# Second cross-attention in a chain with more steps between its stages, bias and key projections moved, residual fused, and identity multiplications during the scatter and the gather

## The edit

Eight edits, all in the part described above:

- The chain of the second cross-attention gets more steps between its stages: TensorE transposes three half units behind the scores instead of two, and weighs the values six instead of four; VectorE combines two behind instead of one, and takes the finished output away over two iterations instead of one; ScalarE copies the transposed tile four behind instead of three.
- Ahead of the loop three items of keys and values are projected instead of six. The third, the values of batch 0, comes behind the query projections, through bank 5. The other three are projected inside the loop.
- The residual add after the affine norm is gone: the second step of the norm adds into X directly, and the row ffn_b2 is added to X earlier, ahead of the wait for the scatter.
- The row proj_b is added to X inside the loop, in four pieces, instead of ahead of it. The small operations on the decays move into the loop too.
- TensorE multiplies the identity with itself 100 times after the gates are transposed, and 12 times after the products with bb2 (the scatter).
- It does so 88 times after the second item of keys, and 12 times between the first two and the next two tiles that are transposed (the gather).
- In the two self-attentions one ScalarE deviation step comes after the extract instead of before it.

```diff
 ROUND_AT = {24: 0, 28: 1, 32: 2, 36: 3}
 REST_AT = {26: 0, 30: 1, 34: 2, 38: 3}
+BIAS_AT = {42: 0, 44: 1, 46: 2, 48: 3}
+BIAS_END = 50
+GAP_SCATTER, GAP_LAND, GAP_GATHER, GAP_NORM = 100, 12, 88, 12
 SQUARE_AT = {56: 0, 58: 1, 60: 2}
 QUARTER = WIDTH // 4
...
 def kv_first(maps):
 
-    return [(b, m) for b in range(2) for m in range(maps)] + [(b, "v") for b in range(maps)]
+    return [(b, m) for b in range(3 - maps) for m in range(maps)] + [(0, "v")]
 
...
     b, n = divmod(j, 2 * C)
     item = {1: (b + 1, 0), 2: (b + 1, 1), 3: (b, "v")}.get(n)
-    return [item] if item and 2 <= item[0] < B else []
+    return [item] if item and item != (0, "v") and item[0] < B else []
 
...
             ln = [0]
 
-            def transpose_tokens(h, wait=True):
+            def transpose_tokens(h, wait=True, between=None):
 
                 for t in range(h * TILES // 2, (h + 1) * TILES // 2):
+                    if between and t % (TILES // 2) == 2:
+                        between()
                     pe.wait_ge(s_xn, ln[0] * TILES + t + 1)
                     if t % 2 == 0:
...
                 order = kv_order(maps)
 
-                def project_kv(b, item):
+                def project_kv(b, item, bank=7):
 
                     sl, row, n = b % CT, KV_ROWS[item], order[b, item]
...
                         for c in range(C):
                             if item == "v":
-                                m = three_passes(ps[:, 7, part * D:(part + 1) * D], x, (slice(None), sl, c, slice(part * P, (part + 1) * P)),
+                                m = three_passes(ps[:, bank, part * D:(part + 1) * D], x, (slice(None), sl, c, slice(part * P, (part + 1) * P)),
                                                  w, (slice(None), row, c, slice(None)), c == 0, c == C - 1)
                             else:
-                                m = three_passes(ps[:, 7, part * SK:(part + 1) * SK], w, (slice(None), row, c, slice(part * P, (part + 1) * P)),
+                                m = three_passes(ps[:, bank, part * SK:(part + 1) * SK], w, (slice(None), row, c, slice(part * P, (part + 1) * P)),
                                                  x, (slice(None), sl, c, slice(None)), c == 0, c == C - 1)
                     m.then_inc(s["kv_filled"], 1)
...
                     weigh_values(s, u)
 
-                for j in range(2 * UNITS + 4):
+                for j in range(2 * UNITS + 6):
                     if j < 2 * UNITS:
                         scores(j)
                     for b, item in kv_half(j):
                         project_kv(b, item)
-                    if 0 <= j - 2 < 2 * UNITS:
-                        transposes(j - 2)
-                    if j % 2 == 0 and j >= 4:
-                        values(j // 2 - 2)
+                    if 0 <= j - 3 < 2 * UNITS:
+                        transposes(j - 3)
+                    if j % 2 == 0 and 0 <= j // 2 - 3 < UNITS:
+                        values(j // 2 - 3)
                     if j == 2 * UNITS:
                         sum_squares(0, 0)
...
                     i.then_inc(ring.filled, 1)
 
-            def keep_busy(times):
+            def keep_busy(bank, times):
 
                 for _ in range(times):
-                    pe.matmul(ps[:, 7, 0:P], ident, ident, start=True, stop=True)
-
-            keep_busy(14)
+                    pe.matmul(ps[:, bank, 0:P], ident, ident, start=True, stop=True)
+
+            keep_busy(7, 14)
             transpose_tokens(0)
             wait_weights("l0x")
...
             pe.wait_ge(s_gwT, 2)
 
+            keep_busy(3, GAP_SCATTER)
             for t in range(TILES):
                 if t % 2 == 0:
...
                 if t % 2:
                     i.then_inc(s_fd, 1)
+            keep_busy(3, GAP_LAND)
             pe.wait_ge(s_dd, ringD.fills)
 
...
             w = W["l1x"]
             project_kv = kv_projection(st["l1x"], 2)
-            for b, item in kv_first(2):
-                project_kv(b, item)
+            first = kv_first(2)
+            project_kv(*first[0])
+            project_kv(*first[1])
+            keep_busy(6, GAP_GATHER)
             for h in range(2):
-                transpose_tokens(h)
+                transpose_tokens(h, between=lambda: keep_busy(6, GAP_NORM * (1 - h)))
                 project_features(h, w[:, 0], ringA)
                 project_features(h, w[:, 1], ringD)
+            last_in_5 = max(n for n in range(ringD.fills) if ringD.banks[n % len(ringD.banks)] == 5)
+            pe.wait_ge(s_dd, last_in_5 + 1)
+            project_kv(*first[2], bank=5)
             s = st["l1x"]
             pe.wait_ge(s["qk_ready"], 8)
...
                 order = kv_order(maps)
 
-                def drain_kv(b, item):
+                def drain_kv(b, item, bank=7):
 
                     sl = b % 2
                     act.wait_ge(s["kv_filled"], order[b, item] + 1)
                     if item == "v":
-                        x = act.activation(vs[:, sl].rearrange("p h d -> p (h d)"), ps[:, 7, :], ACT.Copy)
+                        x = act.activation(vs[:, sl].rearrange("p h d -> p (h d)"), ps[:, bank, :], ACT.Copy)
                     elif bias is None:
                         x = act.activation(kts[:, sl, item].rearrange("p c n -> p (c n)"), ps[:, 7, :], ACT.Copy)
...
                        .then_inc(s_tree_hi, 1)
 
-                for j in range(2 * UNITS + 3):
+                for j in range(2 * UNITS + 4):
                     if j == 2 * UNITS + 2:
                         deviation_rms(slice(0, 6))
-                    if j >= 3:
-                        evac(j - 3)
+                    if j >= 4:
+                        evac(j - 4)
                     if j < 2 * UNITS:
                         exps(j, 0)
...
                     if on(k - 2):
                         evac(k - 2)
-                    if k == TILES + 1:
-                        deviation(0)
                     if on(k - 3):
                         extract(k - 3)
                     if k == TILES + 1:
+                        deviation(0)
                         deviation(1)
                 deviation(2)
...
             run_blocks(act, gelus)
             drain_kv = kv_drain(st["l1x"], 2, None)
-            for b, item in kv_first(2):
-                drain_kv(b, item)
+            first = kv_first(2)
+            drain_kv(*first[0])
+            drain_kv(*first[1])
             deviations(2)
 
...
                 drain_transposes(h)
                 drain_queries(h, 0, st["l1x"]["qk_ready"])
+            drain_kv(*first[2], bank=5)
             act.activation(dk[:, 0:2], v("decay"), ACT.Exp, scale=-1.0).then_inc(s_dk, 1)
             cross_difference(st["l1x"], drain_kv)
...
                             i = dve.tensor_scalar(dst[:, t, :], src[:, t, :], mv[:, t, 0:1], rstd[:, t:t + 1], ALU.subtract, ALU.mult)
                         else:
-                            i = dve.scalar_tensor_tensor(out=dst[:, t, :], in0=src[:, t, :], scalar=mv[:, t, 0:1],
+                            i = dve.scalar_tensor_tensor(out=src[:, t, :], in0=src[:, t, :], scalar=mv[:, t, 0:1],
                                                          in1=rows[:, ROWS.index(affine[0]), :], op0=ALU.subtract, op1=ALU.mult)
                         if affine is None and done is not None:
...
                         link(i)
                         for t in (2 * pair, 2 * pair + 1):
-                            i = dve.scalar_tensor_tensor(out=dst[:, t, :], in0=dst[:, t, :], scalar=rstd[:, t:t + 1],
-                                                         in1=rows[:, ROWS.index(affine[1]), :], op0=ALU.mult, op1=ALU.add)
+                            shift = rows[:, ROWS.index(affine[1]), :] if affine[1] else dst[:, t, :]
+                            i = dve.scalar_tensor_tensor(out=dst[:, t, :], in0=src[:, t, :], scalar=rstd[:, t:t + 1],
+                                                         in1=shift, op0=ALU.mult, op1=ALU.add)
                             if done is not None:
                                 i.then_inc(done, 1)
...
                     x.then_inc(s["p_ready"], 1)
 
-                for j in range(2 * UNITS + 4):
+                for j in range(2 * UNITS + 7):
                     if j < 2 * UNITS:
                         maxes(j)
                     if 0 <= j - 1 < 2 * UNITS:
                         sums_inverse(j - 1)
-                    out, new = (j - 5) // 2, (j - 3) // 2
+                    out, new, drained = (j - 7) // 2, (j - 3) // 2, (j - 8) // 2
                     if j % 2 and 0 <= out < UNITS:
                         copy_inverse(s, out)
-                    if j % 2 and 0 <= out < UNITS:
                         scale_values(s, out)
                     if j % 2 and 0 <= new < UNITS:
                         dve.wait_ge(s["sums_ready"], 2 * new + 2)
                         widen_inverse(s, new, ri[:, new % 4, :].rearrange("p (r m) -> p r m", m=2)[:, :, 0])
```

(38 more changed lines are left out.)

## The program it belongs to

```python
# layer 0, last part: attention, then a mixture of 8 experts, top 2
h = layernorm(x + o, g1, b1)
topv, topi = jax.lax.top_k(softmax(h @ wg), 2)        # w: gates on the two experts
h1 = gelu(jnp.einsum('bsd,edf->ebsf', h, w1) + bb1)
y = jnp.einsum('ebsf,efd->ebsd', h1, w2) + bb2
x = x + layernorm(h + einsum('ebsd,bse->bsd', y, w), g2, b2)
# layer 1: differential cross-attention
q1, q2 = norm(x) @ q1_w.T, norm(x) @ q2_w.T           # split into 16 heads
k1, v1 = key @ kv1_w.T ; k2 = key @ kv2_w.T
attn1 = softmax(q1 @ k1.T * SCALE) ; attn2 = softmax(q2 @ k2.T * SCALE)
o = (attn1 - (lambda_1 - lambda_2 + 0.1) * attn2) @ v1
x = x + rms_norm(o) * norm_w @ proj_w.T + proj_b
# then: retention with a convolution, and a tree-shaped feed-forward
```

## The kernel as it stood

| what | value |
|---|---|
| median of 3 runs | 1003.71 us (998.76 to 1004.27) |
| the profiled execution | 1000.28 us, its span 998.5 us |
| mean granted TensorE clock | 0.915 |
| PE busy | 839.0 us (84%) |
| DVE busy | 760.5 us (76%) |
| ACT busy | 590.2 us (59%) |
| POOL busy | 98.6 us (10%) |
| chain that ended last | PE 64%, DVE 16%, ACT 11%, issue 4%, POOL 3%, DMA 2% |

### One profiled run, no edit

One profiled execution on the slowest core, in us unless ns is written; L12 is line 12 of the kernel. 1 busy time (PEld: TensorE's weight loads), 2 busy tenths in 40 slices (PEclk: granted clock), 3 DMA queues, 4 the chain that ended last, 5 costly groups with the idle time before them and its releaser, 6 DMA issues.

```text
span 998.5 us, 20131 instructions
## 1 busy us (share of the span) xinstructions
PE 839.0 (84%) x7412; PEld 699.3 (70%) x7412; DVE 760.5 (76%) x1806; ACT 590.2 (59%) x1475; POOL 98.6 (10%) x186
## 2 busy tenths in 40 slices
PE   6899998966976619999999446999999987689997
PEld 5688886555555419999999323777777766578886
DVE  4689887796496617888888475788887877999886
ACT  4688883654453306777774225788888885244333
POOL 0000001031040240000003600111111110000000
PEclk9999999979997559999999867899999998899999
DMA  7352310301400045665552303011111002000001
GB/s 258 128 191 97 112 61 1 126 3 35 199 3 11 20 140 188 232 231 223 217 215 85 93 2 127 1 44 44 43 44 44 22 16 112 1 1 1 1 1 43
DMA packets 33814, 85.26 MB, mean 85 GB/s; under 512 B 5816, under 2 KB 15552, under 8 KB 29248
## 3 DMA queue, kind: packets, MB, share of 16 engines
q1 hardware_dynamic: 28112, 75.99, 21.4%
q0 software_dynamic: 1536, 4.20, 1.3%
q10 hardware_dynamic: 4080, 3.93, 1.1%
HBM read 62.61 MB, written 19.40 MB: 82 GB/s over the span
## 4 chain that ended last, share of the span: by engine, by line
PE 64%; DVE 16%; ACT 11%; issue 4%; POOL 3%; DMA 2%; SPq 0%; ACTq 0%; DVEq 0%; POOLq 0%
PE ps L606 26%; PE ps L966 8%; PE ps L636 7%; PE ps L642 5%; PE ps L585 4%; ACT e L1252 3%; PE ps L650 3%; DVE mx L1704 2%; POOL moe_in L2213 2%; PE ps L796 2%; DVE self_max L1776 1%; PE ps L595 1%; DVE stat L1556 1%; ACT kts L1186 1%; DVE p L1782 1%
## 5 line engine op out<-in xcount | busy, mean ns | idle before, releaser
L1252 ACT ACTIVATE e<-ps,mx 128x256 f32<-128x256 f32 x256 | 119.5, 481 | 37.6 <-DVE mx L1704 37.5
L636 PE MATMUL ps<-kts,QM 32*128 32x256 f32 x768 | 94.2, 414 | 10.2 <-ACT e L1252 5.1
L1704 DVE TENSOR_REDUCE mx<-ps 128x4 f32<-128x1024 f32 x64 | 78.2, 1224 | 26.8 <-PE ps L636 25.9
L636 PEld LDWEIGHTS ps<-kts,QM 32*128 32x128 f32 x768 | 57.1, 191 | 30.5 <-issue 18.5
L1992 DVE TENSOR_TENSOR w_lo<-big_a,w_hi 128x1024 fp32r<-128x1024 f32 x60 | 72.9, 1222 | 4.1 <-ACT w_hi L1398 4.0
L1429 ACT ACTIVATE gact<-ps,bb1s 128x256 f32<-128x256 f32 x120 | 50.4, 471 | 38.8 <-PE ps L606 21.9
L1398 ACT ACTIVATE w_hi<-big_a 128x1024 fp32r<-128x1024 f32 x60 | 63.3, 1060 | 15.9 <-PE ps L966 15.6
L606 PE MATMUL ps<-xb_hi,w_hi 128*128 128x256 f32 x240 | 69.2, 288 | 3.0 <-DVE xb_lo L1975 1.6
L606 PE MATMUL ps<-xb_lo,w_hi 128*128 128x256 f32 x240 | 67.8, 282 | 0.0
L606 PE MATMUL ps<-xb_hi,w_lo 128*128 128x256 f32 x240 | 67.7, 282 | 0.0
L966 PE MATMUL ps<-w_hi,h_hi 128*128 128x256 f32 x240 | 67.1, 280 | 0.3 <-DVE h_lo L1985 0.3
(11 more groups left out here) (243 smaller groups left out, 2500.2 us busy)
## 6 DMA issues: line engine op xcount, KB each, us to landing
big_a<-in_we SPq DMA_DIRECT2D x30, 1024.0 KB, 6.8
ctxs<-in_ctxT SPq DMA_DIRECT2D x16, 256.0 KB, 3.4
ctx_parts<-ctx_hi SPq DMA_DIRECT2D x16, 256.0 KB, 2.0
ctx_parts<-ctx_lo SPq DMA_DIRECT2D x16, 256.0 KB, 2.5
ctx_hi<-ctx_parts SPq DMA_DIRECT2D x16, 256.0 KB, 2.7
ctx_lo<-ctx_parts SPq DMA_DIRECT2D x16, 256.0 KB, 3.4
moe_in<-big_b SPq DMA_DIRECT2D x5, 768.0 KB, 4.6
xs<-moe_in SPq DMA_DIRECT2D x15, 256.0 KB, 5.3
```

Source lines behind the costliest of these rows:

```text
L636: return pe.matmul(ps[:, bank, half * SK:(half + 1) * SK], QM[32 * r:32 * r + 32, mp, g, b * 2 * S:(b + 1) * 2 * S], kts[32 * r:32 * r + 3 ...
L1252: i = act.activation((e1, e2)[mp][:, u % 4, r * SK:(r + 1) * SK], ps[:, r, mp * SK:(mp + 1) * SK], ACT.Exp, bias=mx[:, u % 4, n:n + 1], ac ...
L1704: dve.tensor_reduce(mx[:, u % 4, 4 * hp:4 * hp + 4], ps[:, 2 * hp:2 * hp + 2, :].rearrange("p r (m n) -> p (r m) n", m=2), X_AXIS, ALU.max ...
```

## Expected

The prediction took TensorE to bound the loop (busy 165.11 of 170 us), with a chain of waits ahead of it. Its terms, 5 + 2.1 + 3 + 2.1 + 6 - 3 - 1 + 1, gave about 15 us: 988 us, range 978 to 999.

## Measured

Run time went down by 1.2%.

| what | before | after |
|---|---|---|
| median of 20 runs | 1002.71 us (997.78 to 1006.75) | 998.77 us (984.82 to 1003.80) |
| ratio | | 0.9883, 95% interval 0.986 to 0.9906 |
| the profiled execution | 1000.28 us, span 998.5 us | 1001.29 us, span 999.5 us |
| mean granted TensorE clock there | 0.915 | 0.928 |

The 20 executions of the changed kernel fall into two groups of ten, 985 to 997 us and 1000 to 1004 us, and the ratio is taken from the quicker one; the profiled execution lies in the other. Over all executions the medians are 0.4% apart (998.77 against 1002.71 us), and the same kernel timed again gave a ratio of 0.9953 over all its executions. So the change made the kernel faster, by 1.2% in the quicker group and by about 0.1% in the other (its median is 1001.36 us).

The account below looks back on a forecast made before the run.

Parts of the forecast that it names:

- VectorE's operations ahead of the loop: Between gather and loop: three residual adds leave the chain, 2.1 us; bias add and decay operations leave it, about 3 us.
- The 3 us for the value projections: Ahead of the loop: the moved value items were to cost about 3 us, set against the gains.
- The looser chain: In the loop: wins only TensorE's small waits, about 0.3 of 13 us in each of 16 batches, 5 us.
- The clock at the loop's start: First loop iterations: TensorE no longer idles 5.12 us, so the clock should not fall back; an estimated 6 us saved.
- The identities: Gather: first projections recover 2.1 us, less 1 us for 12 multiplications; scatter: 2 us back, maybe 1 us late, net 1.
- The strongest way to slower: Multiplications at half clock throughout, scatter's end 20 us after tokens landed, gather's delay projections, loop lengthens: about 1012 us; slower 0.07.

## Afterwards

### Why the time came out where it did, and which step failed

The changed kernel is quicker by about 4 us over all its executions (medians 998.77 against 1002.71 us), where 15 were forecast. The gain comes from two things: VectorE's operations left the chain of waits ahead of the second cross-attention's loop (3 us), and more steps between the stages of that loop shorten it (4.3 us at full clock). The gain stayed small mainly because the forecast gain of 6 us from TensorE's clock did not come: behind a pause of 1.71 us at the loop's start TensorE ran some 13.5 us at half clock, which cost 5.0 us. That is shown by filling the pause: with eight more identity multiplications in it the clock stood at 1.00, the loop's first eight half units took 22.17 instead of 27.16 and 27.19 us, and the kernel's ratio to the one before went from 0.9953 to 0.9891 (the intervals, 0.9925 to 0.998 and 0.9868 to 0.9914, do not overlap).

The table cuts the time at the same instructions in every kernel: the router's first product, the loop's first maxima, the maxima of its ninth and of its 61st half unit (of 64), and the first product of the output projection behind it. Each column is one execution, us; "tight" is the changed kernel with the loop's chain of the kernel before.

| stretch | before | changed, two traces | pause filled | no identities | tight | tight, no identities |
|---|---|---|---|---|---|---|
| router to the loop | 276.34 | 273.53, 273.01 | 272.54 | 272.47 | 273.24 | 272.32 |
| first eight half units | 27.45 | 27.16, 27.19 | 22.17 | 22.19 | 23.62 | 23.61 |
| next 52 | 169.99 | 167.97, 167.92 | 167.97 | 167.97 | 170.82 | 170.85 |
| from there to the output projection | 19.51 | 23.67, 20.61 | 19.05 | 20.57 | 20.84 | 19.89 |
| clock from 610 to 640 us | 0.66 | 0.77, 0.77 | 1.00 | 1.00 | 1.00 | 1.00 |
| clock from 800 to 835 us | 0.90 | 0.76, 0.90 | 0.89 | 0.85 | 0.85 | 0.85 |

1. **VectorE's operations ahead of the loop: right in kind.** The residual adds, the bias add and the decay operations were to leave the chain, 5 us, with 3 us against them for value projections that moved. The chain of the changed kernel no longer has them, and without any identity multiplication the stretch from the router to the loop took 272.47 against 276.34 us, 3.9 us less. The 3 us for the value projections did not show there: the one that moved behind the query projections ran from 607.61 to 609.60 us, beside VectorE's copies of the queries, for which the scores waited until 609.63. A part of the gain comes back in the loop, which now has the bias rows and the decays: 52 half units took 170.85 us with the chain of before and these operations inside, 169.99 in the kernel before. No run put one of these operations back by itself, so the share of each is read from the chain and not measured.

2. **The looser chain: right.** The prediction read 5 us from TensorE's small waits. With the clock at 1.00 in both and no identities, 60 half units took 190.16 us with the looser chain and 194.46 with the chain of before: 4.3 us. By whole times it was 0.0053 of 1002 us, about 5 us, give or take 4. The waits that went are VectorE's combination for GpSimd's factor (9.0 us in all from 640 to 800 us) and TensorE's values for ScalarE's copy (4.1 us); TensorE's wait for ScalarE's copy of the keys grew from 0.9 to 3.7 us. A plain batch takes 12.61 instead of 13.02 us, but four batches take 53.2 us in all with either chain.

3. **The clock at the loop's start: the step that failed.** The prediction said that with the bias add gone and key projections moved there TensorE no longer idles 5.12 us, so that the clock does not fall back and 6 us are saved. The pause did shrink, to 1.71 us, and the clock fell all the same: 0.77 on the mean from 610 to 640 us in the two traces of the changed kernel, with scores of 2.08 instead of 1.13 us from 617.90 us on. It fell at about 616.5 us, after products had run at full clock with pauses of 1.71 and 0.36 us between them. The first eight half units took 27.16 us, 0.3 less than in the kernel before, and not 6. With the pause filled they took 22.17 us; the 5.0 us are what the prediction had counted as won. The Trainium skill, in "TensorE: Matmul & The Clock Gate", section "A second HAM failure mode: psum-queue depth-cycling", tells of a kernel whose clock swings because TensorE idles briefly between groups of products. The trace here agrees in part: the clock fell behind short pauses of 1.71 and 0.36 us, but once and not in a swing, and behind the same 1.71 us it stayed at 1.00 in the kernel with the chain of before.

4. **The identities: their mechanism right, their worth not.** They were to give back 2.1 us in the first projection, less 1 us for the 12 that delay it, and 1 us at the scatter. At the gather this held: the first projection took 7.13 us with them and 8.87 without, and the 12 multiplications fell mostly into 2.68 us in which TensorE waited for VectorE anyway. From the first normalised tokens that TensorE turned to the loop's first maxima it took 24.81 us in the changed kernel, 26.25 without identities: 1.4 us gained, where 1.1 were predicted. At the scatter they lost: TensorE took up the first tokens 36.93 us after the router, against 33.22 before and 33.89 without identities. The 100 multiplications (25.34 us) and the products with bb2 (3.71 us) were done 32.5 us after the router, ahead of the tokens; the 12 behind them, for which the prediction had no term at the scatter, took another 4.57 us. With the scatter's alone the stretch from the router to the loop took 274.48 us, 2.0 more than without any. In sum the two are worth nothing up to the loop (273.53 and 273.01 against 272.47 us). Beyond it the kernel without any had a ratio of 0.9885 against 0.9953, and its clock did not fall at the loop's start. With those of the scatter alone it was 0.9912 and the clock 0.94 there, with those of the gather alone 0.9943 and 0.74.

5. **The strongest way to slower** (identities at half clock throughout, tokens delayed by 20 us) did not come: the clock rose at about 347 us, 6 us after they began at 341.06, and TensorE was ready 3.7 us later after the router than before.

The median of 998.77 us lies 0.23 us inside the upper end of the range (978 to 999 us), and that it does is luck: the 6 us from the clock were missing, and the likeliest time of 988 us and the sum of 15 us came near only in the changed kernel's quicker executions. None of these was traced, so that the clock held at the loop's start in them is likely but not shown; their mean clock was higher (0.935 to 0.953 against 0.925 to 0.931 in the 20 executions). The kernel with the pause filled came to 992.13 us, 10 us under the kernel before on its chip.

A second stretch moves the time, for which the prediction has no term and on which no experiment acts: the end of the loop, where the clock falls too. From the 61st half unit to the output projection the two traces of the changed kernel took 23.67 us with a mean clock of 0.76 from 800 to 835 us and 20.61 us with 0.90; the kernel with the scatter's identities alone had 1.00 and took 18.29 us. This is as large as the effects above, so single traces do not show what the looser chain costs or gains behind the 61st half unit.

Not settled: why the gather's identities and the fall of the clock some 25 us behind the last of them go together. In the three traces with them, the looser chain and an unfilled pause the clock stood at 0.50 behind the loop's start; in the two without them it hardly did (1.00 and 0.94), though the pause was as long (1.73 and 1.71 us) and the instructions between are the same. Nor is it settled why the chain of before kept its clock behind that pause (1.00 in both traces); TensorE was not busier there (3.31 and 3.75 of 5 us in the two stretches from 615 to 625 us, at 1.00). So filling the pause held the clock here, but the pause alone does not decide that it falls. The Trainium skill, in "TensorE: Matmul & The Clock Gate", section "What's actually happening", says that the number of products that one and the same kernel runs at the low clock differs from run to run. The changed kernel's executions differ likewise: of the 12 of its second timing three had a mean clock of 0.941 to 0.945 and took about 990 us, nine had 0.926 to 0.937 and took 997 us or more.

### What to carry to other kernels

Before adding work that only keeps TensorE's clock up, look at what the trace has behind it: a pause cut from 5.1 to 1.7 us can still lose the clock, and the place for such work is the pause itself, in a size that just fills it (8 multiplications of 0.24 us gained 5 us at the loop's start, 212 elsewhere gained nothing in sum). Count everything that stands between the filling and the work that waits: here 12 multiplications more made TensorE 3 us late. Read the worth of a step more between the stages of a loop from the small waits of the engine that bounds it: 5 us were read here and 4.3 measured, and one wait grew as others went. Time a kernel whose clock can go either way in several executions, and compare stretches between the same two instructions, with the second placed where every kernel has done the same work: a looser chain reaches an instruction in the middle of the loop's last iterations with less done than a tight one (from the first sums of squares to the output projection it still took 8.61 us with the looser chain and 4.78 with the tight one, both without identities).

### What was not expected of the hardware

- The granted clock fell to 0.50 although TensorE's longest pause in the 5 us before was 1.71 us, and came back some 13.5 us later although TensorE was busy all the while (10.00 of the 10 us from 620 to 630 us; 2.08 us for scores that take 1.13). Behind the same pause the kernel with the chain of before kept 1.00, although TensorE was busy only 3.31 and 3.75 of 5 us in the two stretches from 615 to 625 us.
- One execution (of the kernel with identities at the gather only) had 0.95 instead of 1.00 as its highest granted clock from beginning to end; its projections took 7.45 us instead of 7.13. It still took 996.54 us, among that kernel's quicker executions.
- The same instructions ahead of the router took 333.49 us in that execution and 339.83 us in the changed kernel's second one. A difference of 6 us in untouched code is as large as the effects looked for, which is why the stretches above are counted from one instruction to another and not from the start.
